# Gathers that name only the partitions which may have a neighbour

## What was changed

The program now knows for each slot how many nodes at most have it (`NODES_WITH`, in steps of 32), and a gather names only these partitions. Of a layer's 113 gathers 12 become shorter: six of tile 0 (96, 64 and four times 32 partitions) and one each of tiles 1, 3, 14, 19 and 23 (64, 32, 96, 96, 64); 768 of 14464 rows per layer are no longer fetched. Operations that read a shortened row use the same partitions. The scores that are not fetched any more are overwritten by a memset with -1e30 after the addition of scores, nine memsets per layer in layers 1 to 3, behind one more wait in six tiles. In layer 0 four additions of two rows at once are split in two and one copy is added. A small part of the ring is cleared in the setup, where nine memsets of a limit are added. `ORDERS` holds the same order for every layer.

```diff
-TILES_WITH = [26, 24, 20, 15, 10, 6, 4, 2, 1, 1, 1, 1, 1, 1]
+NODES_WITH = [3328, 3008, 2528, 1888, 1280, 768, 416, 192, 96, 64, 32, 32, 32, 32]
+TILES_WITH = [-(-n // P) for n in NODES_WITH]
...
+def filled(t, k):
+
+    return min(P, NODES_WITH[k] - t * P)
...
+def short(t):
+
+    spans = []
+    for a in range(0, P, 32):
+        n = sum(filled(t, k) > a for k in range(SLOTS[t]))
+        if a == 96 and spans and spans[-1] == (64, 96, n):
+            spans[-1] = (64, P, n)
+        elif n < SLOTS[t]:
+            spans.append((a, a + 32, n))
+    return spans
...
+def additions(t):
+
+    ops = []
+    for n, c in halvings(SLOTS[t]):
+        if filled(t, n - c) == filled(t, n - 1):
+            ops.append((n - 2 * c, n - c, c, filled(t, n - 1), n == 2))
+        else:
+            ops += [(n - 2 * c + i, n - c + i, 1, filled(t, n - c + i), n == 2) for i in range(c)]
+    return ops
...
     # tensor, sums
-            e.matmul(p_num[s % 3].rearrange("p (a o) -> p a o", a=2), ident, halves(GB[:, BASE[l, s] + of[n][0], :])[:, :, 0:HALF],
+            m = filled(ORDERS[l][s], of[n][0])
+            e.matmul(p_num[s % 3].rearrange("p (a o) -> p a o", a=2), ident[0:m, :], halves(GB[0:m, BASE[l, s] + of[n][0], :])[:, :, 0:HALF],
...
     # gpsimd, setup
+        memset(REST, 0.0)
...
+        for t in range(NT):
+            for a, b, n in short(t):
+                memset(CAP[a:b, t:t + 1], float(n))
...
     # gpsimd, rows_of
-                e.indirect_dma_start(GB[:, BASE[l, s] + k, 0:ROW], None, dr["T"][l],
-                                     bass.IndirectOffsetOnAxis(ap=(IDP if l else IDX)[:, t, k:k + 1], axis=0)).then_inc(S[f"gather{s % 8}"], 16)
+                n = filled(t, k)
+                e.indirect_dma_start(GB[0:n, BASE[l, s] + k, 0:ROW], None, dr["T"][l],
+                                     bass.IndirectOffsetOnAxis(ap=(IDP if l else IDX)[0:n, t, k:k + 1], axis=0)).then_inc(S[f"gather{s % 8}"], 16)
...
     # vector, layer 0
+                    if last and m < P:
+                        added(e.tensor_copy(X[m:P, t, :], GB[m:P, base, 0:D]))
...
     # vector, shifted
             soft(e.tensor_tensor(u, d, SM[:, l % 2, t:t + c, 0:NH].unsqueeze(2).broadcast_to([P, c, n, NH]), ALU.add))
             yield
+            if any(short(t + q) for q in range(c)):
+                soft.wait()
+            for q in range(c):
+                for a, b, k in short(t + q):
+                    soft(e.memset(u[a:b, q, k:n, :], LOW))
             soft.wait()
...
     # vector, weigh
+                m = filled(ORDERS[l][s], k)
+                both = row(k, m).rearrange("p a (h o) -> p a h o", o=D // NH)
+                p = u[0:m, k, :].rearrange("p (a h) -> p a h", a=2).unsqueeze(3).broadcast_to([m, 2, NH // 2, D // NH])
...
     # vector, layer 3
-                        blend(e.scalar_tensor_tensor(y, GB[:, base + k, 0:D], u[:, k, :], y, ALU.mult, ALU.add))
+                        m = filled(ORDERS[3][s], k)
+                        blend(e.scalar_tensor_tensor(y[0:m], GB[0:m, base + k, 0:D], u[0:m, k, :], y[0:m], ALU.mult, ALU.add))
```

More of the change, by code:

```diff
@@ L28 @@
 GUESS = float(0x5F3759DF - (1 << 30) - (1 << 22))
-TILES_WITH = [26, 24, 20, 15, 10, 6, 4, 2, 1, 1, 1, 1, 1, 1]
+NODES_WITH = [3328, 3008, 2528, 1888, 1280, 768, 416, 192, 96, 64, 32, 32, 32, 32]
+TILES_WITH = [-(-n // P) for n in NODES_WITH]
 SLOTS = [sum(t < n for n in TILES_WITH) for t in range(NT)]
 TOTAL = sum(SLOTS)
-ORDER = [24, 22, 23, 20, 21, 18, 19, 16, 17, 15, 13, 14, 11, 12, 10, 8, 9, 6, 7, 4, 5, 0, 1, 2, 3, 25]
-FIRST = [sum(SLOTS[t] for t in ORDER[:s]) for s in range(NT + 1)]
+def filled(t, k):
[9 more added lines that the diff above has]
+    return spans
+ORDERS = [[24, 22, 23, 20, 21, 18, 19, 16, 17, 15, 13, 14, 11, 12, 10, 8, 9, 6, 7, 4, 5, 0, 1, 2, 3, 25]] * 4
+FIRST = [[sum(SLOTS[t] for t in order[:s]) for s in range(NT + 1)] for order in ORDERS]
 NS = 32
@@ L51, in units_ahead @@
 def units_ahead(l, s):
-    return sum(len(units(i, t)) for i in range(1, l + 1) for t in (ORDER if i < l else ORDER[:s]))
+    return sum(len(units(i, t)) for i in range(1, l + 1) for t in (ORDERS[i] if i < l else ORDERS[l][:s]))
 def halvings(n):
@@ L104, in places @@
     for l in range(4):
-        for s, t in enumerate(ORDER):
+        for s, t in enumerate(ORDERS[l]):
             if at + SLOTS[t] > NS:
@@ L412, in edges @@
     assert at[0] <= after
+    REST = f(at[0], after - at[0])
     at[0] = after
@@ L452, in edges @@
         while s < NT:
-            t, n = ORDER[s], SLOTS[ORDER[s]]
-            c = 2 if ORDER[s + 1:s + 2] == [t + 1] and SLOTS[t + 1] == n and BASE[l, s + 1] == BASE[l, s] + n else 1
+            t, n = ORDERS[l][s], SLOTS[ORDERS[l][s]]
+            c = 2 if ORDERS[l][s + 1:s + 2] == [t + 1] and SLOTS[t + 1] == n and BASE[l, s + 1] == BASE[l, s] + n else 1
             for i in range(c):
@@ L459, in edges @@
     XV_AFTER = [next(r for r in range(max(s, FIRST_XV), NT) if r == NT - 1
[L460 to L463, removed]
+                     or NT * (FIRST[0][r + 1] - FIRST[0][FIRST_XV]) >= (s - 2) * (TOTAL - FIRST[0][FIRST_XV])) for s in range(NT)]
+    STEP_OF_LAST = [order.index(NT - 1) for order in ORDERS]
+    SETUP = dict(ident=2, xpad=3, mark=9, eight=10, start=11, id=13, upper=15, mrow=21, ones=22, we=23, ones16=24, classes=25, line=26,
+                 sm=27, cap=27 + len(set(SLOTS)) + sum(len(short(t)) for t in range(NT)))
     def bank(kind, which, k):
@@ L480, in wait_gather @@
     def wait_gather(e, l, s):
-        e.wait_ge(S[f"gather{s % 8}"], 16 * (l * sum(SLOTS[t] for t in ORDER[s % 8::8]) + sum(SLOTS[t] for t in ORDER[s % 8:s + 1:8])))
+        e.wait_ge(S[f"gather{s % 8}"], 16 * (sum(SLOTS[t] for i in range(l) for t in ORDERS[i][s % 8::8]) + sum(SLOTS[t] for t in ORDERS[l][s % 8:s + 1:8])))
     def wait_used(e, l, s, k):
-        n = FIRST[s] + k + 1
+        n = FIRST[l][s] + k + 1
         if l == 0:
@@ L489, in wait_used @@
         elif l < 3:
-            e.wait_ge(S["summed"], units_ahead(l, s) + max(i for i, (first, _) in enumerate(units(l, ORDER[s])) if first <= k) + 1)
+            e.wait_ge(S["summed"], units_ahead(l, s) + max(i for i, (first, _) in enumerate(units(l, ORDERS[l][s])) if first <= k) + 1)
         else:
@@ L494, in adds_ahead @@
     def adds_ahead(s):
-        return sum(max(len(halvings(SLOTS[t])), 1) for t in ORDER[:s])
+        return sum(max(len(additions(t)), 1) + (SLOTS[t] > 1 and filled(t, 1) < P) for t in ORDERS[0][:s])
     def wait_num_read(e, l, s):
@@ L525, in wait_stored @@
         e.wait_ge(S[f"stored{s % 2}"], 16 * (l * NT // 2 + s // 2 + 1))
-        if s == STEP_OF_LAST:
+        if s == STEP_OF_LAST[l]:
             e.wait_ge(S["stored_end"], 16 * (l + 1))
@@ L608, in sync @@
                 e.dma_start(WLF[0][:, 0:4 * D], dr["PW"][4]).then_inc(S["w_end"], 16)
-            for s, t in enumerate(ORDER if l < 3 else []):
+            for s, t in enumerate(ORDERS[l] if l < 3 else []):
                 buf = WO[s % 2]
@@ L695, in own_self @@
         def own_self(s):
-            t = ORDER[s]
+            t = ORDERS[0][s]
             n = rows(t)
@@ L734, in products @@
         def products(l, s, k):
-            t, m = ORDER[s], (l + 1) * NT + s
+            t, m = ORDERS[l][s], (l + 1) * NT + s
             n, ht = rows(t), HT[m % 2]
@@ L751, in scores_of @@
         def scores_of(s):
-            t, m = ORDER[s], 3 * NT + s
+            t, m = ORDERS[2][s], 3 * NT + s
             n = rows(t)
@@ L761, in sums @@
         def sums(l, s, n):
-            i, of = l * NT + s, units(l, ORDER[s])
+            i, of = l * NT + s, units(l, ORDERS[l][s])
             if n == 0:
@@ L780, in mean @@
             e.wait_ge(S["mrow"], l + 1)
-        node_tr(ORDER[0], NT)
+        node_tr(ORDERS[0][0], NT)
         for s in range(NT):
@@ L786, in tensor @@
                 if s + 1 < NT and k == (1 if s == NT - 2 else 3):
-                    node_tr(ORDER[s + 1], NT + s + 1)
+                    node_tr(ORDERS[0][s + 1], NT + s + 1)
         e.wait_ge(S["fl"], 1)
@@ L794, in tensor @@
                 if 0 <= r - 4 < NT:
-                    node_tr(ORDER[r - 4], (l + 1) * NT + r - 4, None if l == 1 else WO[(r - 4) % 2])
-                n = len(units(l, ORDER[r - 1])) if r - 1 < NT else 0
+                    node_tr(ORDERS[l][r - 4], (l + 1) * NT + r - 4, None if l == 1 else WO[(r - 4) % 2])
+                n = len(units(l, ORDERS[l][r - 1])) if r - 1 < NT else 0
                 for k in range(max(n, 4)):
@@ L805, in tensor @@
                 mean(1)
-        for s, t in enumerate(ORDER):
+        for s, t in enumerate(ORDERS[3]):
             m, n = 4 * NT + s, rows(t)
-            e.wait_ge(S["blended"], FIRST[s + 1])
+            e.wait_ge(S["blended"], FIRST[3][s + 1])
             turn_rows(Y[s % 2], n, m)
@@ L928, in exp @@
                 return
-            w = c * SLOTS[ORDER[s]] * HEADS[l]
+            w = c * SLOTS[ORDERS[l][s]] * HEADS[l]
```

(72 more changed lines are left out.)

## The program it belongs to

```python
x   = normal((3327, 512));  adj = bernoulli(0.00120228, (3327, 3327))

# layer 0
h = maximum(layernorm(x), 0)
agg = (adj > 0) @ h / maximum(deg, 1)
x = x + relu(concat([h @ W_self + b_self, agg @ W_nb + b_nb]) @ W_comb + b_comb)
# layers 1 to 3, per head
h = maximum(layernorm(x), 0);  Wh = h @ W
e = leaky_relu(f_src[:, None] + f_dst[None, :], 0.2)
attn = softmax(where(adj > 0, e, -9e15))
x = x + attn @ Wh            # layer 2: x + elu(attn @ Wh)
```

## The kernel as it stood

| | |
|---|---|
| median of 3 runs | 1098.96 us |
| the profiled execution | 1096.25 us, span 1094.4 us |
| GpSimd (POOL) busy | 609.3 us, 473.8 us of it in the 452 gathers |
| VectorE (DVE) busy | 758.8 us |
| TensorE (PE) busy | 848.2 us |
| ScalarE (ACT) busy | 426.1 us |
| rows gathered by software DMA, share of 16 DMA engines | 150.79 MB, 47.8% |

### One profiled run, no edit

How to read it: one execution, slowest core, us unless ns; L and a number is a source line. 1 busy time by engine, 2 the same in 40 slices (tenths; PEclk the granted TensorE clock), 3 DMA queues, 4 the chain that set the end, 5 groups by cost and what they waited for, 6 DMA issues and landing times. The chain is left out here.

```text
span 1094.4 us, 11189 instructions
## 1 busy us (share of the span) xinstructions
PE 848.2 (78%) x2766; PEld 471.5 (43%) x2766; DVE 758.8 (69%) x2304; ACT 426.1 (39%) x1277; POOL 609.3 (56%) x612
## 2 busy tenths in 40 slices
PE   0889969999928847869999979577899838875535
PEld 0344434433306735745666546244444523332212
DVE  3899985953348849918689985478889825736283
ACT  3686868111104523524445425265554611100000
POOL 5002501576767777327777720577777057777771
PEclk9989989999968988998999999688899959987777
DMA  9998998948888988537888831578887157677761
GB/s 354 413 397 314 380 423 252 315 119 251 269 267 275 299 269 255 176 116 223 245 235 234 231 94 41 144 221 247 234 232 229 41 150 203 199 206 197 185 190 53
DMA packets 85677, 251.07 MB, mean 229 GB/s; under 512 B 18310, under 2 KB 21798, under 8 KB 81513
## 3 DMA queue, kind: packets, MB, share of 16 engines
q0 software_dynamic: 44976, 150.79, 47.8%
q1 hardware_dynamic: 33116, 85.89, 21.4%
q10 hardware_dynamic: 7516, 13.63, 3.5%
HBM read 203.42 MB, written 53.66 MB: 235 GB/s over the span
## 5 line engine op out<-in xcount | busy, mean ns | idle before, releaser
L1143 POOL DMA_INDIRECT arena<-T,arena x452 | 473.8, 1048 | 275.5 <-issue 172.2
L771 PE MATMUL psum<-arena,misc 128*128 128x512 f32 x388 | 201.8, 642 | 30.5 <-DVE arena L1522 22.8
L747 PE MATMUL psum<-arena 128*128 128x264 f32 (+1 forms) x832 | 210.8, 398 | 17.1 <-ACT arena L866 17.1
L747 PEld LDWEIGHTS psum<-arena 128*128 128x128 f32 (+1 forms) x832 | 157.9, 194 | 83.1 <-ACT arena L866 36.6
L670 PE MATMUL psum<-misc,arena 128*128 128x128 f32 (+1 forms) x520 | 86.4, 292 | 124.4 <-ACT arena L850 68.1
L1522 DVE TENSOR_TENSOR arena<-arena 128x512 f32<-128x512 f32 x226 | 149.6, 689 | 1.2
L670 PEld LDWEIGHTS psum<-misc,arena 128*128 128x128 f32 (+1 forms) x520 | 65.9, 149 | 166.2 <-ACT arena L850 79.6
L819 PE MATMUL psum<-arena 128*128 128x512 f32 (+1 forms) x208 | 113.1, 694 | 19.1 <-ACT arena L863 19.1
L850 ACT ACTIVATE arena<-arena 128x512 f32<-128x512 f32 x104 | 85.5, 823 | 94.7 <-DVE arena L1400 49.4
L771 PEld LDWEIGHTS psum<-arena,misc 128*128 128x128 f32 x388 | 73.2, 204 | 97.1 <-issue 66.1
L1309 DVE FIND_INDEX8 arena<-arena 128x8 uint32<-128x674 f16 x130 | 108.9, 855 | 0.0
(11 more groups left out here) (143 smaller groups left out, 997.0 us busy)
## 6 DMA issues: line engine op xcount, KB each, us to landing
arena<-in_adj SPq DMA_DIRECT2D x25, 1663.5 KB, 11.5
T<-arena SPq DMA_DIRECT2D x75, 260.0 KB, 3.8
arena<-T,arena POOLq DMA_INDIRECT x452, 4.2
T<-arena ACTq DMA_DIRECT2D x25, 256.0 KB, 9.0
XV<-in_x SPq DMA_DIRECT2D x1, 6400.0 KB, 30.6
XV<-arena ACTq DMA_DIRECT2D x25, 256.0 KB, 3.9
PW<-arena POOLq DMA_DIRECT2D x5, 1024.0 KB, 27.8
arena<-in_x SPq DMA_DIRECT2D x1, 3072.0 KB, 17.8
```

The costliest lines, as they stand in the source:

```text
L747: last = e.matmul(p_wh[0:n, a, :], ht[:, k, 0:n], WL[l][:, k, a, :], start=k == 0, stop=k == 3)
L771: e.matmul(p_num[s % 3].rearrange("p (a o) -> p a o", a=2), ident, halves(GB[:, BASE[l, s] + of[n][0], :])[:, :, 0:HALF], start=n == 0, st ...
L1143: e.indirect_dma_start(GB[:, BASE[l, s] + k, 0:ROW], None, dr["T"][l], bass.IndirectOffsetOnAxis(ap=(IDP if l else IDX)[:, t, k:k + 1], ax ...
```

## A guess before measuring

From the second layer on, it saw GpSimd's gather issue racing VectorE and TensorE, with issue pace setting the last layer's time. 1098.96 us minus 4 gained plus 2 lost gave about 1097 us, range 1088 to 1102.

## Measured

Faster: a run takes 0.64% less time than it did.

The changed kernel takes 1089.71 us (median of 8 runs, 1085.77 to 1093.62) against 1097.89 us for the kernel before in its runs beside it (1095.03 to 1099.71): a ratio of 0.9936, 95% interval 0.9918 to 0.9954, about 7 us faster by the ratio. The profiled execution took 1085.77 us (span 1084.0 us) and is the fastest of the eight, so its trace shows more gain than the typical run: 10.4 us of span.

A forecast was written before the change was run, and what follows sets the result against it.

The forecast's parts named there:

- The issue shrinks by a third of the rows: GpSimd's gather issue: shortened gathers save a third of 23 us, 8 us, half on the path (layer 0, last layer): 4 us gained.
- The idle time of VectorE was read as a hiding place: VectorE before the score addition: 90 us idle waiting for gathers hides most of the cost of added memsets and waits.
- 2 us lost with their waits: VectorE, three attention layers: 27 memsets at most 5 us, 18 extra waits 2 us, mostly hidden, so 2 us lost.
- The layers whose consumers set the end gain little: Where VectorE and TensorE, still busy after most gathers are issued, set a layer's end, earlier gathers buy little; no size given.
- the 100 us from 600: Window with only 34 gathers left, TensorE 83 us and VectorE 70 us busy: the consumers set the end.
- The operations on fewer partitions are free: VectorE's row products on fewer partitions keep their 0.69 us, since their free size is unchanged; no cost counted.
- a change within 0.5%: Whole kernel: the time stays within 0.5% of the kernel before; chance 0.63.
- the case that it gave 0.27: Whole kernel: faster by over 0.5%; chance 0.27.
- Its other way: Issue shrinks nearly with the rows and gathers are late for consumers in three layers: about 1085 us; no separate chance given.

## Review

### Why the forecast of the time held and its sum did not

**The outcome and its main cause.** The change made the kernel 7 us faster (ratio 0.9936, interval 0.9918 to 0.9954), because the last gathers of tile 0 (the nodes with the most neighbours), which VectorE waits for, land earlier. In layer 3 the very last one landed 2.7 us after its issue and 5.9 us before. VectorE's wait for tile 0 fell from 13.74 to 9.71 us in layer 0 and from 11.94 to 8.38 us in layer 3. With all gathers on 128 partitions again, and the rest of the change kept, the kernel took 1100.8 us, a ratio of 1.0046: the short gathers are the whole gain, and the rest is a loss. They are worth 1.1% by these two ratios, and 0.9%, 10 us, in the changed kernel whose sums on TensorE run on all 128 partitions (ratio 0.9908). The traces put about 3.4 us of it in layer 0, 2.2 in layer 1, nothing in layer 2 and 3.7 in layer 3, from one execution per kernel.

**Two things made the old gathers late.** In each of the last four of tile 0, at least 96 of 128 partitions read the same empty row. With full gathers that read 128 different rows instead, in as many bytes, the last one landed after 3.7 us instead of 5.8 us, the waits in layers 0 and 3 fell by 2.2 and 2.1 us, and the ratio was 0.9990 instead of 1.0046. Fetching fewer rows gave the rest: 3.7 to 2.7 us to landing, and 0.9990 to 0.9936. That is about half each by the ratios; the times of whole layers do not confirm so much for the one row (layer 3 took 207.5 us with different rows and 208.0 without), so the shares stay open. In the kernel before, the times to landing of the last six gathers of tile 0 in layer 3 rise from one to the next: 3.6, 4.1, 4.3, 5.2, 5.4 and 5.9 us. They are issued 1.25 us apart and landed 1.45 to 2.15 us apart, so each of the last ones stood behind the one before. Why many reads of one row are slow, no run shows.

**The issue shrinks by a third of the rows: wrong.** The forecast put the gain, 4 us, on GpSimd's issue: it took a third of the 23 us that 24 full gathers' worth of issue would be, and half of that on the path. All 452 gathers lost 3.5 us of GpSimd's time (473.8 to 470.3), and a gather of 32 partitions took 0.86 us for 0.95. Of the 3.56 us by which the wait for tile 0 fell in layer 3, the faster issue of its last six gathers gave 0.33 us and the earlier landing of the last one 3.2 us. The length of the instruction says nothing of the landing. The Trainium skill's page "Perfetto Trace Analysis", section "DMA Instruction — SWDGE (GPSIMD)", states that the profiler's end of such an instruction is the last descriptor written and not the data moved, and this trace agrees: 0.95 us against 5.9 us to landing. From the page "DMA: Bandwidth & Descriptors" of the Trainium skill, section "Anatomy of one DMA — SWDGE (gpsimd) path" (2.0 us and the bytes at 436 GB/s), an estimate for a gather of 128 rows of 2080 bytes is 2.6 us and for 32 rows 2.2 us; the traces show 3.7 and 2.7 us, and a full gather that mostly reads one row 5.8 to 5.9 us, which that rule of bytes does not give.

**The idle time of VectorE was read as a hiding place: half right.** The forecast used VectorE's 90 us of idle time ahead of the scores only to hide the memsets. The memsets cost nothing that the runs show: 27 of them with a median of 0.06 us, 1.8 us in all, where the forecast had 2 us lost with their waits. But the same row named its releaser, the gathers' landing, and its longest waits stood before tile 0, whose gathers the change shortens most. That was the place to price.

**The layers whose consumers set the end gain little: held in layer 2, not in layer 1.** Layer 2 took 193.2 us with short gathers and 192.2 us before, both with TensorE's sums on 128 partitions. Layer 1 took 205.0 to 205.9 us in the three kernels with short gathers there and 207.3 to 207.8 us in the five others. The forecast had read from the 100 us from 600 that VectorE and TensorE set the end there; but near that end VectorE waited 2.46 us for the gathers of tiles 2 and 3, and in the changed kernel it did not wait. That wait is a part of the 2.2 us at most, since it was only 0.18 to 1.54 us in the other four kernels with full gathers there; where the rest comes from stays open. With short gathers in layers 1 and 2 alone the ratio was 1.0029, against 1.0046 with none short: 0.17%, which the overlapping intervals cannot tell from nothing. With short gathers in the last layer alone the ratio was 1.0059 and no gain shows, although its wait for tile 0 fell to 8.20 us and its layer 3 took 205.1 us for 208.0.

**The operations on fewer partitions are free: wrong for TensorE.** The forecast looked at VectorE, where the weighing did keep its time (0.69 us), and left out TensorE's sums in layers 1 and 2, which the change cuts to 32, 64 or 96 partitions. These narrow matmuls alone, put into the kernel before, cost 0.53% (ratio 1.0053, 1.0033 to 1.0073): after a run of seven with 32 partitions TensorE's granted clock fell from 2.4 to 1.2 GHz in the tail of layer 2, where TensorE shows 4.00 us busy in every 4 us. A matmul of 32 partitions took 606 ns before the fall, when one of 128 took 590 ns, and 941 ns after it; over tile 0's sums and those of the next tile TensorE lost 4.1 us. With these sums on 128 partitions again the changed kernel took 1086.28 us, ratio 0.9908 (0.9883 to 0.9933), and the clock stayed at 2.4 GHz there. That is 0.28% less than with the narrow sums, a difference that the two intervals leave uncertain.

So the time, forecast as 1097 us and measured as 1089.71, fell in the range by luck: two terms were wrong and worked against each other. The short gathers gained about 10 us, through their landing, where 4 us stood for their issue, and the narrow matmuls, which stood at nothing, took back about 3 us (0.9908 to 0.9936). The forecast also held a change within 0.5% for the most likely (0.63); the measured 0.64% lies in the case that it gave 0.27. Its other way, 1085 us with gathers late for their consumers in three layers, had the three layers right (0, 1 and 3) and the reason wrong: the issue did not shrink with the rows.

### What to carry to other kernels

Judge a gather by the time from issue to landing of the last one that the consumer needs, not by the length of its instruction, and look first at the tiles for which the consumer waits longest. Where many partitions of a gather fetch the same filler row, leave them out, or else let them fetch different rows, and overwrite the result. Don't cut a matmul's partitions just because the rest are zeros: here it saved no time (606 ns against 590) and cost TensorE its clock. And when an average over 100 us says that the consumers set the end of a stage, look at the last waits of that stage before the gathers are written off.

### What the runs showed of the hardware

- The last of a row of full gathers in which at least 96 partitions read one HBM row landed after 5.8 to 6.4 us (5.9 in layer 3 and 6.4 in layer 0 of the kernel before); with 128 different rows it landed after 3.7 us, with 32 rows after 2.7 us.
- Issuing an indirect gather for 32 partitions took GpSimd 0.86 us, for 128 partitions 0.95 us.
- Matmuls that read 32 partitions were followed by a fall of TensorE's granted clock to 1.2 GHz (0.50 in the window from 841.5 to 845.5 us) without an idle stretch in the profile; the same stretch with 128 partitions kept 2.4 GHz. All six kernels with such matmuls show this fall at or just behind TensorE's sums of tile 0 in layer 2, and neither of the two without them does.
